# A block table made in two parts, with late scatters among the expert blocks

## The edit

The table is made in two parts. The eleven fused groups hold 29,568 rows; whatever the routing, at least (29,568 - 8 x 511) / 512, rounded up, so 50 blocks are full before the last two groups are routed. Their entries (`SURE`) are computed in route from the counts of the fused groups; the other 26 (`LATE`) are computed in run_experts, in five pieces of VectorE work on every second block from block 4. Of the 48 late scatters, 12 (first group, first choice) stay in route; 24 go ahead of POOL's block 0 and 12 ahead of its block 8. The fills behind the eight ends go from route to the row loads, ahead of block 7. The loads of blocks from 50 on wait for the scatters, fills and the second part of the table. In route, the order of work is rewritten by hand: both groups' statistics and normalising come first, splits of the experts' weights are put between and behind the gates, and the routing's first product is plain fp32 from a copied transpose in two matmuls, where it was a split fp32r product in five.

```diff
+    fused_rows = TOP_K * FUSED_GROUPS * PIECES_OF_GROUP * TILES_OF_PIECE * TOKEN_ROWS
+    sure = -(-(fused_rows - NE * (BLOCK - 1)) // BLOCK)
...
@@ route
+            for g in range(NG):
+                load(g)
+            dma(w1_sb[:, 0, :], w1[0:128, :], weights_in)
+            dma(w1_sb[0:THIRD, 1, :], w1[128:E, :], weights_in)
...
+            dma(raw_down[:, :, 0, :], down_w[:, 0:128, :].rearrange("n p o -> p n o"), raw_in[0])
...
             for m in range(M2):
                 dma(kept["down_b"][:, :, m], down_b[:, m * 128:(m + 1) * 128].rearrange("n p -> p n"), weights_in,
                     allow_slow_non_contiguous=True)
...
-            sp.wait_ge(table_step, 1)
-            for e in range(NE):
-                first = sp.value_load(kept["end_of"][0:1, e:e + 1], min_val=0, max_val=NE * CAP - BLOCK)
-                fill_block(bass.ds(first, BLOCK), e, filled)
-            sp.wait_ge(filled, 32 * (SPARE + NE))
-            for j in range(TOP_K):
-                for p in range(XB - j):
-                    sp.wait_ge(scattered[j][p], 16 * C * len(range(p, NG, XB - j)))
+            sp.wait_ge(weights_in, 16 * N_WEIGHTS)
...
-            deviation(0)
-            for g in range(NG + 2):
-                if 0 <= g - 1 < NG:
-                    scatter(g - 1, 0)
-                if g + 1 < NG:
-                    deviation(g + 1)
-                if 0 <= g - 2 < NG:
-                    scatter(g - 2, 1)
+            for g in range(NG):
+                deviation(g)
+            pool.wait_ge(gate_step, GATE_OPS)
+            for c in range(C):
+                scatter_late(nc, kept, 0, 0, c)
...
-                for i, moving in enumerate(MOVING):
-                    last = pe.matmul(hidden[n % 2][0:RH, 0:N], w1_st[:, i, :], x_st[n % 2][:, moving, :],
-                                     start=(i == 0), stop=(i == NL - 1))
+                pe.matmul(hidden[n % 2][0:RH, 0:N], w1_sb[:, 0, :], xT[n % 2][:, 0, :], start=True, stop=False)
+                pe.matmul(hidden[n % 2][0:RH, 0:N], w1_sb[0:THIRD, 1, :], xT[n % 2][0:THIRD, 1, :], start=False, stop=True
+                          ).then_inc(hidden_ready, 1)
...
@@ route, VectorE
             statistics(0)
+            shifts(0)
+            statistics(1)
+            copy(0)
+            shifts(1)
+            copy(1)
+            first_table()
+            copy(2)
+            for i in range(0, 5):
+                split_weights(i)
             dve.wait_ge(weights_in, 16 * N_WEIGHTS)
+            gate(0)
+            for i in range(5, 9):
+                split_weights(i)
+            gate(1)
+            nc.vector.tensor_copy(kept["end_of"][:], base[0:1]).then_inc(table_step, 1)
+            for i in range(9, 13):
+                split_weights(i)
             second(0)
+            for i in range(13, 2 * NE):
+                split_weights(i)
...
@@ run_experts, SyncE
             for b in range(BLOCKS):
+                if b == XB:
+                    for e in range(NE):
+                        end = sp.value_load(kept["end_of"][0:1, e:e + 1], min_val=0, max_val=NE * CAP - BLOCK)
+                        fill_rows(sp, kept, bass.ds(end, BLOCK), e)
+                if b == SURE:
+                    sp.wait_ge(late_table, TABLE_OPS)
+                    sp.wait_ge(filled, 32 * (SPARE + NE))
+                    for g in range(LAST_GROUPS):
+                        sp.wait_ge(late_scattered[0][g], 16 * C)
+                    sp.wait_ge(late_scattered[1][0], 16 * C * LAST_GROUPS)
...
@@ run_experts, GpSimd
+            pool.wait_ge(second_ready, 2)
+            for c in range(C):
+                scatter_late(nc, kept, 0, 1, c)
+            for c in range(C):
+                scatter_late(nc, kept, 1, 0, c)
             for b in range(BLOCKS):
+                if b == SECOND_CHOICE:
+                    pool.wait_ge(second_ready, 4)
+                    for c in range(C):
+                        scatter_late(nc, kept, 1, 1, c)
...
@@ run_experts, VectorE
+                if b % 2 == 0 and TABLE <= b < TABLE + 10:
+                    next(table)
+                if b == SECOND:
+                    second(1)
```

More of the change, by code:

```diff
@@ L361, in expert_store @@
     return {
[L362 removed]
+        "cap": CAP, "blocks": blocks, "spare": blocks - least, "sure": sure, "per": -(-tokens // BLOCK),
         "scale": sb("k_scale", [TOKEN_ROWS, tokens // TOKEN_ROWS]),
@@ L1414, in expert_weights @@
     kept["down_b"] = sb("k_downb", [128, NE, M2])
+    TP, C = TOKEN_ROWS, TILES_OF_PIECE * PIECES_OF_GROUP
+    SURE, LATE = kept["sure"], kept["blocks"] - kept["sure"]
+    kept["xn"] = [sb(f"k_x{g}", [TP, C, ROW]) for g in range(LAST_GROUPS)]
+    kept["gate2"] = [sb(f"k_gate2_{g}", [TP, C]) for g in range(LAST_GROUPS)]
+    kept["slot"] = [[sb(f"k_slot_of{j}{g}", [TP, C], I32) for g in range(LAST_GROUPS)] for j in range(TOP_K)]
+    kept["token_of"] = sb("k_token_of", [TP, C], I32)
+    kept["fill"] = sb("k_fill", [128, SLOTS, E])
+    kept["fill_end"] = sb("k_fill_end", [128, NE + kept["spare"], SLOTS, ROW - E])
+    kept["full"] = sb("k_full", [1, kept["per"]])
+    kept["block"] = sb("k_block", [1, kept["blocks"]])
+    kept["ones_row"] = sb("k_ones_row", [1, NE])
+    kept["taken"] = sb("k_taken", [1, NE + 1])
+    kept["count"] = sb("k_count", [1, NE])
+    kept["over"] = sb("k_over", [1, NE, kept["per"]])
+    kept["need"] = sb("k_need", [1, NE])
+    kept["upto"] = sb("k_upto", [1, NE])
+    kept["past"] = sb("k_past", [1, NE, max(SURE, LATE)])
+    kept["past_need"] = sb("k_past_need", [1, NE, max(SURE, LATE)])
+    for name in ("expert", "done", "left", "left_rows", "row"):
+        kept[name] = sb("k_" + name, [1, max(SURE, LATE)])
 def route(nc, ctx, sems, sb_const, kept, mixed, w1, b1, w2, b2, down_w, down_b, up_w):
@@ L1434, in route @@
     NG = TOKENS // (N * G) - G0
[L1435 to L1438, removed]
+    CAP, SPARE, SURE, PER = kept["cap"], kept["spare"], kept["sure"], kept["per"]
+    assert TOKENS == (G0 + NG) * N * G and NG == LAST_GROUPS == 2 and E == 192 and RH == 96 and E + 2 <= ROW
     ident = sb_const["ident"]
@@ L1458, in route @@
     minus_half = sb("r_mh", [TP, C])
[L1459 to L1462, removed]
+    h_in = [sb(f"r_h{p}", [TP, C, E]) for p in range(NG)]
+    xn, gate2, slot, token_of = kept["xn"], kept["gate2"], kept["slot"], kept["token_of"]
+    xT = [sb(f"r_xT{p}", [128, 2, N]) for p in range(2)]
     uT = [sb(f"r_uT{p}", [RH, N]) for p in range(2)]
@@ L1478, in route @@
     base, first_row = kept["base"], kept["first_row"]
[L1479 to L1482, removed]
+    fill, fill_end = kept["fill"], kept["fill_end"]
+    block_i = sb("r_block_i", [1, kept["blocks"]], I32)
     full_i = sb("r_full_i", [1, PER], I32)
[L1484 to L1496, removed]
+    before_taken = sb("r_before_taken", [1, NE])
+    up_taken = sb("r_up_taken", [1, NE])
     turned = [ps(f"r_turned{p}", [128, 2, BANK]) for p in range(2)]
@@ L1558, in wait, with wait_copied @@
             eng.wait_ge(semaphore, value)
+    def wait_copied(eng, n):
+        if n < 0:
+            return
+        if n < COPIED_BY_DVE:
+            eng.wait_ge(copied_by_dve, n + 1)
+        else:
+            eng.wait_ge(copied_by_act, n + 1 - COPIED_BY_DVE)
     with nc.Block() as blk:
@@ L1570, in load @@
                     rows = src[first:first + N].rearrange("(p t) e -> p t e", t=T)
[L1571 to L1579, removed]
+                    dma(h_in[g][:, T * i:T * (i + 1), :], rows, h_loaded[g])
+            for g in range(NG):
+                load(g)
+            dma(w1_sb[:, 0, :], w1[0:128, :], weights_in)
+            dma(w1_sb[0:THIRD, 1, :], w1[128:E, :], weights_in)
             dma(b1_sb[:], b1.rearrange("(p a) -> p a", a=1), weights_in)
             dma(w2_sb[:], w2, weights_in)
+            dma(b2_bc[:], b2.rearrange("(a b o) -> a b o", a=1, b=1).to_broadcast([TP, 1, NE]), weights_in)
+            dma(raw_down[:, :, 0, :], down_w[:, 0:128, :].rearrange("n p o -> p n o"), raw_in[0])
+            for first in (0, THIRD):
+                dma(raw_down[first:first + THIRD, :, 1, :], down_w[:, 128:E, :].rearrange("n p o -> p n o"), raw_in[0])
+            for m in range(M2):
+                dma(raw_up[:, :, m, :], up_w[:, m * 128:(m + 1) * 128, :].rearrange("n p o -> p n o"), raw_in[1])
             for m in range(M2):
@@ L1584, in _ @@
                     allow_slow_non_contiguous=True)
[L1585 to L1591, removed]
             sp.wait_ge(made, MADE)
@@ L1697, in count_before, with copy @@
                           ).then_inc(prefix_ready, 1)
+            turn(0)
+            turn(1)
             pe.wait_ge(weights_in, 16 * N_WEIGHTS)
-            for g in range(NG):
-                n = G * g
-                turn(n)
-                turn(n + 1)
-                hide(n)
-                turn(n + 2)
-                hide(n + 1)
-                score(n)
-                hide(n + 2)
-                score(n + 1)
-                score(n + 2)
```

(139 more changed lines are left out.)

204 lines of the change are left out of this document (93 added, 111 removed).

## The program it belongs to

```python
def _L0_ffn_ref(x, w1, b1, w2, b2, down_w, down_b, up_w, gamma, beta):
    logits = _gelu(x @ w1 + b1) @ w2 + b2
    routing = jax.nn.softmax(logits, axis=-1)
    topv, topi = jax.lax.top_k(routing, TOP_K)          # TOP_K = 2 of 8 experts
    sparse = jnp.sum(jax.nn.one_hot(topi, E) * topv[..., None], axis=-2)
    sparse = sparse / (jnp.sum(sparse, axis=-1, keepdims=True) + EPS)
    z = _gelu(jnp.einsum('bsh,ehd->bsed', x, down_w) + down_b)
    expert_out = jnp.einsum('bsed,edh->bseh', z, up_w)
    moe_out = jnp.einsum('bseh,bse->bsh', expert_out, sparse)
    return _layer_norm(x + moe_out, gamma, beta)
...
h = h + _L0_ffn_ref(_layernorm(h, axis=-1), ...)
```

## Baseline

| what | before |
|---|---|
| time, median of 3 | 3127.43 us (3116.17 to 3129.9) |
| the profiled execution's own time | 3116.56 us |
| its span | 3114.8 us |
| PE / DVE / ACT / POOL busy | 84% / 69% / 59% / 53% |
| granted TensorE clock, mean | 0.937 |
| route, from the first POOL work to the last scatter | about 2273 to 2391 us |
| run_experts, result scatters | from 2417.9 us |

### Profiler output for the unedited kernel

One profiled execution on the slowest core, in us unless ns is written; L12 is line 12 of the kernel. 1 busy time (PEld: TensorE's weight loads), 2 busy tenths in 40 slices (PEclk: granted clock), 3 DMA queues, 4 the chain that ended last, 5 costly groups with the idle time before them and its releaser, 6 DMA issues. The chain is left out here.

```text
span 3114.8 us, 65487 instructions
## 1 busy us (share of the span) xinstructions
PE 2620.1 (84%) x22360; PEld 1866.6 (60%) x22360; DVE 2140.0 (69%) x4857; ACT 1823.3 (59%) x3739; POOL 1646.3 (53%) x2251
## 2 busy tenths in 40 slices
PE   3999589999999999999999999999841999999243
PEld 3988556655665656565555565565431888888121
DVE  2555467776777676767677777777554888888486
ACT  3565245656565656565565665655432777777475
POOL 0000245546675757666667676665534566666254
PEclk9999789999999999999999999999955999999666
DMA  7664376665665666674656656655355455554896
GB/s 152 178 175 109 57 74 77 79 74 87 87 95 78 98 79 97 83 98 75 96 82 94 89 88 88 93 83 74 59 138 137 140 151 157 150 158 122 226 288 186
DMA packets 397815, 354.38 MB, mean 114 GB/s; under 512 B 87172, under 2 KB 365912, under 8 KB 393912
## 3 DMA queue, kind: packets, MB, share of 16 engines
q1 hardware_dynamic: 366808, 281.66, 53.2%
q0 software_dynamic: 29568, 59.00, 6.0%
q10 hardware_dynamic: 1120, 9.63, 1.1%
HBM read 166.98 MB, written 101.82 MB: 86 GB/s over the span
## 5 line engine op out<-in xcount | busy, mean ns | idle before, releaser
L1378 DVE TENSOR_REDUCE a_mx<-a_sm 128x2 f32<-128x546 f32 x768 | 556.1, 724 | 314.7 <-PE a_sm L951 284.8
L1030 ACT ACTIVATE a_p<-a_st 128x546 f32<-128x546 f32 x768 | 476.7, 621 | 210.5 <-PE a_st L948 195.8
L948 PE MATMUL a_sm<-a_kst,a_qst 96*128 96x273 bf16 x1536 | 362.8, 288 | 92.1 <-DVE a_mx L1378 84.2
L2023 POOL DMA_INDIRECT results_scratch<-x_y,x_rows x304 | 293.5, 965 | 203.1 <-ACT x_y L2114 132.0
L948 PE MATMUL a_st<-a_qst,a_kst 98*128 98x273 bf16 x1536 | 313.4, 286 | 19.6 <-ACT a_p L1030 15.5
L951 PE MATMUL a_sm<-neg_diag,ident_bf 128*128 128x128 bf16 x1536 | 309.7, 222 | 0.0
L754 POOL TENSOR_SCALAR_AFFINE_SELECT a_p<-a_p 128x508 f32<-128x508 f32 (+1 forms) x384 | 248.5, 672 | 113.1 <-ACT a_p L1030 112.0
L788 POOL DMA_INDIRECT sorted_scratch<-g_x,g_slot_of x264 | 261.9, 992 | 73.4 <-issue 67.6
L948 PEld LDWEIGHTS a_sm<-a_kst,a_qst 96*128 96x128 bf16 x1536 | 151.2, 98 | 234.9 <-DVE a_mx L1378 174.5
L832 POOL TENSOR_TENSOR a_parts<-a_qkr,a_parts 96x1092 bf16<-96x1092 f32 x64 | 144.7, 2261 | 259.2 <-DVE a_parts L1173 259.1
L207 PE MATMUL t_prod<-t_w,t_pixT 128*128 128x191 f32 x1176 | 214.7, 332 | 27.0 <-ACT t_pixT L303 12.0
(11 more groups left out here) (309 smaller groups left out, 6572.1 us busy)
## 6 DMA issues: line engine op xcount, KB each, us to landing
a_qst<-a_parts SPq DMA_DIRECT2D x384, 102.4 KB
a_kst<-a_parts SPq DMA_DIRECT2D x384, 102.4 KB
t_pix<-x SPq DMA_DIRECT2D x42, 896.0 KB, 19.0
x_rows<-sorted_scratch SPq DMA_DIRECT2D x76, 384.0 KB, 3.6
f_r<-results_scratch SPq DMA_DIRECT2D x78, 336.0 KB, 7.8
f_h<-mixed_scratch SPq DMA_DIRECT2D x39, 336.0 KB, 5.8
out<-f_y SPq DMA_DIRECT2D x39, 336.0 KB, 4.1
mixed_scratch<-a_hr SPq DMA_DIRECT2D x64, 192.0 KB
```

Source lines behind the costliest of these rows:

```text
L948: last = pe.matmul(bank[:, t, 0:NT], left[0:rows, h, TILES[t]], right[0:rows, h, 0:NT], start=True, stop=not mask)
L1030: nc.scalar.activation(prob[h // HG][:, h % HG], st[:, :, 0:NT], ACT.Exp).then_inc(exp_done, 1)
L1378: nc.vector.tensor_reduce(mx[:, :, h], sm[:, :, 0:NT], AX.X, ALU.max).then_inc(max_done, 1)
L2023: nc.gpsimd.indirect_dma_start(out=kept["results"][:, :], out_offset=bass.IndirectOffsetOnAxis(ap=rows[b % XB][:, t, 256:257].bitcast(I32) ...
```

## A guess before measuring

PE was taken to bound the expert stage, and the wait before it to be what the change shortens: 43 us gained less 6 us given back, net 37 us, giving 3090 us, 3070 to 3110 in 8 of 10 cases.

## On the chip

The kernel now needs 1.2% less time.

The changed kernel takes 3087.7 us (median of 4, 3079.08 to 3094.07); the kernel before took 3128.66 us beside it (median of 4). The ratio is 0.9875, with a 95% interval of 0.9834 to 0.9916: between 26 and 52 us faster.

A forecast was written before the change was run, and what follows sets the result against it.

The forecast's parts named there:

- The wait for the late scatters: End of routing stage: taking 36 of 48 scatters and the eight end fills off it brings the first row split 43 us earlier.
- The end fills: Eight fills leave the routing stage's wait along with the 36 scatters; their 3.4 MB find DMA at 0.54.
- The walk through the routing stage: DVE with ACT end the stage: gate 0 ends near 2324, gate 1 2341, last split 2349, first row split 2359.
- The expert stage is bound by PE: Expert blocks: PE busy 145 us of 150, 6.22 us a block between result scatters, for 76 blocks either way.
- the second table: Expert stage: its 18 small operations go into a DVE that is 83% busy, at a cost of 3 us.
- POOL's late start: Expert stage: 24 scatters make POOL some 12 us late, 12 more cost 15 us; three result buffers almost cover it; 3 us.
- 43 - 6 = 37 us: Whole kernel: 43 us earlier expert start, less 3 us for POOL and 3 us for the second table.
- The strongest way to slower: Expert stage: result scatters and row loads stall behind late scatters and fills by over 43 us, some 3145 us; slower 0.03.

## Review

### Why the prediction came true, and where some of its steps missed

**The wait for the late scatters was what the change removed: right.** The prediction said that the expert stage could start 43 us earlier once 36 of 48 scatters left the routing stage. It started 39.4 us earlier, measured from the start of the routing stage (128.5 to 89.2 us). With these scatters and the wait for them put back alone, and everything else left as changed, the start came at 130.5 us and the kernel took 3131.5 us against 3125.1 us of the kernel before (ratio 1.0026, 1.0010 to 1.0043). So this wait, gone, is the main cause of the 1.25%, and nothing of the gain is left without it. How much it brings alone isn't measured: by the rows of the kernel before, where VectorE (DVE) was done with its weights 94.8 us into the stage, some 26 us, an estimate; the rest needs DVE's shorter and reordered work as well.

**The end fills: right that they had to leave, not priced.** The prediction took the eight fills behind the experts' ends off the wait too, without a price of their own. With them put back alone the expert stage started 15.8 us later (104.9 us): SyncE issues a pair every 2.65 us, and the row loads come behind the last. The two moves don't add up: while the scatters are in the stage, the fills lie hidden beside them.

**The walk through the routing stage: mis-sized by 4 us.** The prediction had the first gate end 50.5 us into the stage; it ended at 58.7. The last weight split was put at 75.5 us and ended at 81.3. What it missed, besides 1.8 us at the routing's first product (foreseen 23.5 us into the stage, seen at 25.3), was a crossing of two orders: DVE stands 9.52 us at the third weight split, as two rows of DVE's timeline in the kernel after show:

```profile
2315.50 0.41 DVE L38 TENSOR_SCALAR r_w_top<-r_raw_down 128x512 uint32<-128x512 uint32 x1
...
2326.22 0.43 DVE L38 TENSOR_SCALAR r_w_top<-r_raw_down 128x512 uint32<-128x512 uint32 x1 [9.52 <-ACT k_down_st L1703]
```

ACT's copy of the first split, which frees the buffer, stands in ACT's order behind three gelus and a copy of the routing, and these wait for PE. PE had waited 5.9 us for the experts' bias, whose load stands behind the five big ones, and then ran at 1.2 GHz (granted clock 0.50). In another execution of the same code the clock was 0.84 there, and the expert stage started at 83.0 us: some 6 us of this stage are the execution's. With the bias loaded ahead of the big weights the product started at 18.5 us, but ACT, which normalises both groups before its first gelu, then held PE for 4.06 us, and the expert stage started at 82.9 us (granted clock 0.67), much as in that execution without the bias moved. How much the crossing itself costs was not tested.

**"The expert stage is bound by PE": wrong, the step that failed.** PE is busy 97% of it, but it waits 0.20 us a block for DVE, and the 6.22 us of a block are the sum of one loop through DVE and ACT: the split of a block's rows into high and low parts 1.26, its copy on ACT 1.05, the gelu 1.28, the split of the gelu's values (z) 0.73 and 1.26, the results 0.65. In this loop DVE's 17% of idle time is no slack at the place where the table was put. The prediction gave 3 us to the second table; it cost 5.1 us (the expert stage took 490.7 us with the table in it and the scatters back in the routing stage, against 485.6 before). With the table's pieces and the second choice's preparation moved into the 0.93 us that DVE idles ahead of the split of z, the stage's extra fell from 7.2 to 3.7 us, and the part of these two in it to about 1.4 us (the rest is POOL's, as told next).

**POOL's late start: 3 us foreseen as what the result buffers don't cover, 2.1 us found in another way.** The prediction had POOL 12 us late for its first results. They came at 2396.60, 24.8 us behind the first row split instead of 15.9, so 8.9 us late, and three result buffers covered it but for one wait: between 2375 and 2520 ACT waits once, 1.8 us, for a result scatter, DVE and PE never, and no distance of two row splits shows a step of that size beside the table's pieces. But what was deferred cost 2.1 us all the same, 1.9 of them like this: while POOL issues without a pause, DVE's first operation of the z split takes 0.85 us instead of 0.69. That the 3 us came near the 2.1 is luck, as the mechanism was another. The Trainium skill, in SBUF — State Buffer, section Who interferes with whom, says that VectorE in a 2-port mode and GpSimd contend for one shared pair of ports, and that `tensor_scalar` can enter such a mode. Which operation suffers agrees with it: the z split goes from SBUF to SBUF and takes 0.69 us undisturbed, while the row split, the same operation and size from PSUM, takes 1.22 us and stays there beside a busy POOL. The size doesn't agree: the page has the loser blocked for the whole instruction of the other, and here (by POOL's recorded spans, which are rough), where 0.36 us of POOL's instruction were left when DVE began, 0.16 us were lost; where 0.28 us were left, 0.08; and where 0.81 us were left, nothing.

**The sum.** Foreseen were 43 - 6 = 37 us; the traces show 39.4 - 7.2 + 2.6 = 34.8 us, and the medians 41 us, with an interval (26 to 52 us) that holds all three. That 3090 us lies so near the measured 3087.7 us is in part luck: the start was put 3.6 us too early, the cost in the expert stage 1.2 us too low, 2.6 us at the stage's end weren't foreseen, and a single execution moves by more than these. The last 2.6 us are a shorter end of the expert stage (9.0 us from the last result scatter to combine's first work, 6.4 in all traces with deferred scatters, 9.0 with them put back); the cause isn't known. The strongest way to slower, loads and result scatters stuck behind late scatters and fills, didn't come: between 2375 and 2520 PE never waited for a row load, and from block 22 to the end the distance of two row splits is 6.22 or 6.23 us, past block 50 too, whose load waits for everything that was deferred.

### What to carry to other kernels

Where a stage ends in a wait for data that its successor needs only late, split the list of work into what is sure and what isn't, and move the unsure part's traffic behind the start; then look which transfer becomes the next wait (here SyncE's fills, 15.8 us) and move it with it. Before small work is hung on an engine because its busy share leaves room, follow one period of the pipeline from start to start: in a closed loop such work costs all of itself at one place and little at another a microsecond away. When an instruction order interleaves two chains on two engines, see that neither engine's order makes the other wait for the slower chain.

### What the runs showed of the hardware

- Indirect DMAs of 112 rows that stand back to back take POOL 1.25 us from one issue to the next (median in the routing stage before and among the expert blocks after; single ones up to 1.96 us). The 36 that the change deferred held POOL for 46 us before it.
- A pair of fills whose address is read from a table takes SyncE about 2.65 us, though each issue is only 0.55 us; eight pairs took 20.1 us, with the scatters beside them (20.3 us) or not.
- DVE's split of z (SBUF to SBUF, 128x1024) takes 0.69 us when POOL is idle as it starts and 0.85 us when POOL has 0.36 us left of an indirect DMA's instruction; the subtraction behind it, with two inputs from SBUF, stays at 1.22 us beside the same POOL.
- With the same code in the stage, the granted clock from 30 to 50 us into the routing stage was 0.50 in three executions and 0.84 in a fourth. The first gate started 45.6 to 46.9 us into the stage in the three and at 40.9 us in the fourth. Why the clock differed isn't known.
- The routing's first product got slower on PE by the change to plain fp32: 3.5 us in two products at the granted clock of 0.50, for 2.2 us in five fp32r products before. In return DVE does 1.1 us of copies a piece for 2.8 us of splitting.
